# Five graph layers on one core: the probabilities of two attention heads in one copy

## The diff under test

Two heads of a unit, 0 and 1 or 2 and 3, are copied in one transfer of 512 KB. There are two semaphores for the landed copies in place of four. A transfer waits for the exponentials of both of its heads, and for the transposes of both heads two units earlier, which read the same buffer. In SyncE's order head 2 moves from the place behind heads 0 and 1 to that of head 3, one iteration later. The engines' other instructions and their orders are as before.

```diff
-        probs_moved = [sem(f"probs_moved{n}") for n in range(PER_TILE)]
+        probs_moved = [sem(f"probs_moved{n}") for n in range(PER_TILE // 2)]
...
-            def move_probs(u, n):
+            def move_probs(u, pair):
                 if not live(u):
                     return
-                sp.wait_ge(exp_made, heads_per * u + 2 * n + 2)
-                wait(sp, probs_moved[n], 16 * u)
+                heads = slice(2 * pair, 2 * pair + 2)
+                sp.wait_ge(exp_made, heads_per * u + 4 * pair + 4)
+                wait(sp, probs_moved[pair], 16 * u)
                 if live(u - 2):
-                    wait_filled(sp, "t", u - 2, n)
-                sp.dma_start(probs_r[u % 2][:, n].bitcast(F32), probs[u % 2][:, n]).then_inc(probs_moved[n], 16)
+                    for n in range(2 * pair, 2 * pair + 2):
+                        wait_filled(sp, "t", u - 2, n)
+                sp.dma_start(probs_r[u % 2][:, heads].bitcast(F32), probs[u % 2][:, heads]).then_inc(probs_moved[pair], 16)
...
-            for n in range(PER_TILE - 1):
-                move_probs(0, n)
+            move_probs(0, 0)
             load_x(2)
             sp.wait_ge(w_split, mats)
             weights.load(sp, layer + 1)
...
-                move_probs(u, 3)
+                move_probs(u, 1)
                 if masked and g == 1:
                     move_h(b + 2)
-                for n in range(PER_TILE - 1):
-                    move_probs(u + 1, n)
+                move_probs(u + 1, 0)
...
             def exponentials(u, n):
...
-                wait(act, probs_moved[n], 16 * (u - 1))
+                wait(act, probs_moved[n // 2], 16 * (u - 1))
...
             def transpose_probs(u, n):
...
-                pe.wait_ge(probs_moved[n], 16 * (u + 1))
+                pe.wait_ge(probs_moved[n // 2], 16 * (u + 1))
```

## What the kernel has to compute

```python
# masked layer (l1)
scores = einsum('bhqd,bhkd->bhqk', q, k) / sqrt(HD) + beta * adj
scores = where(adj > 0, scores, -9e15)
probs  = softmax(scores, axis=-1)
out    = einsum('bhqk,bhkd->bhqd', probs, v)

# second layer (l2)
a   = einsum('bnhd,bmhd->bhnm', q, k) * SCALE + adj
a   = softmax(where(all(a == 0, -1), -inf, a), axis=-1)
out = einsum('bhnm,bmhd->bnhd', nan_to_num(a), v) @ Wo.T + bo
```

## Baseline

| | |
|---|---|
| time, median of 3 runs | 3163.13 us (3161.14 to 3163.28) |
| the profiled execution: time, span | 3160.16 us, 3158.4 us |
| TensorE (PE) busy | 3036.0 us, 96% of the span |
| its weight loads (PEld) | 2804.0 us, 89% |
| VectorE (DVE), ScalarE (ACT), GpSimd (POOL) busy | 2406.2, 1985.8, 2002.5 us |
| copies of probabilities | 768 issues of 256 KB, 2.8 us median from issue to landing |
| all copies and loads on the dynamic queue | 303024 packets, 469.47 MB |

### Its profile

One profiled execution on the slowest core, in us unless ns is written; L12 is line 12 of the kernel. 1 busy time (PEld: TensorE's weight loads), 2 busy tenths in 40 slices (PEclk: granted clock), 3 DMA queues, 4 the chain that ended last, 5 costly groups with the idle time before them and its releaser, 6 DMA issues. The chain is left out here.

```text
span 3158.4 us, 75330 instructions
## 1 busy us (share of the span) xinstructions
PE 3036.0 (96%) x24768; PEld 2804.0 (89%) x24768; DVE 2406.2 (76%) x8049; ACT 1985.8 (63%) x5779; POOL 2002.5 (63%) x2271
## 2 busy tenths in 40 slices
PE   7999997899999999799999999979999997999998
PEld 7999997788888887688888888869999997999997
DVE  5888887688888887677777777757777775777776
ACT  3444443789889888788888888844444443333332
POOL 4777776344344343577777777747777775666666
PEclk9999999999999999899999999989999998999999
DMA  3222222677777776556555556541222212222222
GB/s 111 92 93 93 92 93 89 210 249 250 252 253 247 253 251 234 189 200 205 205 202 206 196 202 210 190 132 61 68 68 68 68 61 71 92 92 92 92 93 80
DMA packets 303410, 474.28 MB, mean 150 GB/s; under 512 B 24496, under 2 KB 196784, under 8 KB 303024
## 3 DMA queue, kind: packets, MB, share of 16 engines
q1 hardware_dynamic: 303024, 469.47, 44.2%
HBM read 168.17 MB, written 75.50 MB: 77 GB/s over the span
## 5 line engine op out<-in xcount | busy, mean ns | idle before, releaser
L1162 ACT ACTIVATE l_probs<-l_neg_scores,l_neg_max 128x256 f32<-128x256 f32 x1536 | 766.9, 505 | 11.1 <-DVE l_neg_max L1339 6.6
L1339 DVE CUSTOM_DVE_ANT_0 l_neg_scores<-l_s_ps,l_sbias 128x256 f32<-128x256 f32 x1536 | 568.8, 419 | 138.3 <-PE l_s_ps L1541 138.2
L1553 PEld LDWEIGHTS l_m_ps<-l_ident_r,l_probs_r 128*128 128x128 f32 x3072 | 298.7, 141 | 52.4 <-issue 37.9
L1349 DVE COPY l_probs_t<-l_m_ps 128x512 f32<-128x512 f32 x448 | 301.7, 685 | 55.6 <-PE l_m_ps L1553 51.2
L1553 PE MATMUL l_m_ps<-l_ident_r,l_probs_r 128*128 128x128 f32 x3072 | 331.7, 246 | 5.7 <-DMA l_probs_r<-l_probs 5.5
L1035 POOL TENSOR_TENSOR l_fold<-l_neg_scores 128x1024 f32<-128x1024 f32 x96 | 228.0, 2375 | 168.1 <-DVE l_neg_max L1339 163.5
L1162 ACT ACTIVATION_READ_ACCUMULATOR l_probs<-l_neg_scores,l_neg_max 128x1 f32 x1536 | 296.7, 193 | 0.0
L1517 PE MATMUL l_m_ps<-l_ht_hi,l_w_hi 128*128 128x256 f32 x1152 | 225.0, 304 | 2.8 <-DVE l_ht_lo L1315 2.8
L1541 PE MATMUL l_s_ps<-l_qk 32*128 32x256 f32 x3072 | 220.9, 401 | 0.9 <-DVE l_neg_max L1339 0.8
L1541 PEld LDWEIGHTS l_s_ps<-l_qk 32*128 32x128 f32 x3072 | 139.4, 184 | 82.6 <-issue 77.9
L1570 PE MATMUL l_m_ps<-l_probs_t,l_v 128*32 128x256 f32 x3072 | 205.8, 385 | 5.2 <-DVE l_probs_t L1349 2.9
(11 more groups left out here) (276 smaller groups left out, 9073.3 us busy)
## 6 DMA issues: line engine op xcount, KB each, us to landing
l_probs_r<-l_probs SPq DMA_DIRECT2D x768, 256.0 KB, 2.8
graph_adj<-in_adj SPq DMA_DIRECT2D x160, 256.0 KB, 4.3
x<-graph_out SPq DMA_DIRECT2D x96, 384.0 KB, 3.4
graph_x<-x SPq DMA_DIRECT2D x96, 384.0 KB, 4.0
l_h_r<-graph_h SPq DMA_DIRECT2D x62, 384.0 KB, 3.0
graph_x<-in_x SPq DMA_DIRECT2D x32, 384.0 KB, 4.4
l_res<-in_x SPq DMA_DIRECT2D x32, 384.0 KB, 3.8
l_res<-x SPq DMA_DIRECT2D x32, 384.0 KB, 4.5
```

Source lines behind the costliest of these rows:

```text
L1162: nc.scalar.activation(probs[u % 2][:, n, t], neg_scores[u % 2][:, n, t], ACT.Exp, bias=neg_max[b % 2][:, head, t:t + 1], scale=-1.0, accu ...
L1339: nc.vector.tensor_tensor_reduce(neg_scores[u % 2][:, n, t], s_ps[n][:, t], sbias[b % 2][:, t], -scale, LARGE, ALU.add, ALU.min, neg_max[b ...
L1349: nc.vector.tensor_copy(probs_t[u % 2][:, n].rearrange("p k n -> p (k n)"), bank[:]).then_inc(freed, 1)
L1553: done = nc.tensor.transpose(bank[:, at:at + P].bitcast(F32R), probs_r[u % 2][:, n, t, k * P:(k + 1) * P], ident_r[:])
```

## Forecast, written ahead of the run

TensorE was taken to bound the steady part, which gave 0 us; layer starts were allowed 0 to 3 us of cost and 0 to 3 us back from waiting. Forecast 3163 us, range 3153 to 3176.

## Measured

Change in run time: +0.24%.

| | before | after |
|---|---|---|
| time, median of 11 runs each | 3161.00 us (3160.05 to 3163.45) | 3169.04 us (3167.70 to 3171.22) |
| ratio, 95% interval | | 1.0024 (1.0015 to 1.0034) |
| the profiled execution: time, span | 3160.16, 3158.4 us | 3169.36, 3167.6 us |
| issues of copied probabilities, median to landing | 768 of 256 KB, 2.8 us | 384 of 512 KB, 3.4 us |
| packets on the dynamic queue, share of the DMA engines | 303024, 44.2% | 247728, 42.9% |

The change made the kernel 8.0 us slower. Apart from the semaphores that they wait for, the instruction streams of all engines but SyncE are the same in both kernels, so the two traces can be laid side by side. First the windows of the steady parts of both layers, the answer to the earlier trace rows: length, busy PE, PEld, DVE, ACT, POOL, granted clock, DMA share, GB/s.

The account below looks back on a forecast made before the run.

Parts of the forecast that it names:

- TensorE bounds the steady part, and there the sum is 0: Steady part of both attention layers: TensorE busy 200.00 of 200.00 and 250.00 of 250.00 us, so the change moves 0 us.
- The guess for a pair's landing, 5.6 us: Steady part: a 256 KB copy lands in 2.8 us (median); if twice the bytes took twice the time, 5.6 us.
- the leads of 6.4 and 7.2 us: Unit read: 6.43 us from head 1's exponentials ending to head 0's transposes, 7.20 us from head 3's to heads 2 and 3's.
- Each layer's start costs 0 to 3 us in all: Start of each layer: lead is shortest and head 2 goes behind the next layer's weights; 0 to 3 us for both layers.
- the 17.6 us of waiting: Transposes' weight loads stood 17.6 us in all for copied probabilities, over 3072 of them; 0 to 3 us might come back.
- Both layers alike: Layer starts: one allowance of 0 to 3 us was made for both attention layers, without telling them apart.
- The strongest way to slower: Masked layer: crowded pairs landing in 9.2 us make TensorE wait 2.0 us in each of 32 graphs, 64 us.
- the 3227 us: Kernel's end if crowded pairs made TensorE wait 64 us in the masked layer.
- The halved issues are worth nothing: Issuing queue: halving 768 issues to 384 frees it, but it is not on the path, so little to gain.

## Review

### Why the prediction was wrong

**Main cause.** The kernel became 8.0 us slower (3161.00 to 3169.04 us) because of the order that pairing forces on the copies, not because of their size. A kernel with the pairs' order and waits but single transfers of 256 KB took 3168.84 us, and the changed kernel beside it 3168.36, where the kernel before took 3160.44. The largest part that the profiles show is one event. At the start of the second attention layer the copy of head 2 of the first unit now leaves with head 3's, behind the three weight matrices of the next layer, while all DMA engines are full (share 1.03, 345 GB/s). TensorE stands 4.37 us at head 2's transposes, and then runs the next projections at a granted clock of 0.50, the lower of its two levels, for 5.13 us in place of 2.87. From TensorE's first instruction of that layer to its first `mix` it takes 37.00 us in place of 30.57.

That it is this event was tried from three sides, beside which the kernel before took 3162.11 us. With head 2 of the first unit alone put back ahead of the weights, the kernel took 3163.86 us. With the load of the weights put behind the first copies and all pairs kept, it took 3162.13 us. The kernel before with only head 2 of the first unit made late took 3165.89 us. The profiles of all kernels fall into two groups by this stretch, from TensorE's first instruction of the second layer to its first `mix`: 36.35 to 38.78 us in the four where head 2 leaves late behind the weights, 29.65 to 33.06 us in the four where it does not. By the medians the late head 2 costs 3.8 us where it alone was made late, and 6.3 of the 8.0 go where it alone was put back; where the rest arises is not shown. The Trainium skill, in "DMA: Bandwidth & Descriptors", section "Queues, rings and completion order", says that each DMA engine consumes the descriptors of one issuer's ring in their order. The trace agrees: the copy of head 2 that left ahead of the weights landed in 2.4 us, and the one issued at 1299.64 us, behind the weights, landed in 8.4 and was awaited until 1308.12.

**Step by step.**

- *TensorE bounds the steady part, and there the sum is 0.* Right. 88 units of the masked layer took 635.57 us on TensorE before and 635.64 after. The guess for a pair's landing, 5.6 us, was too long (median 3.4), and the leads of 6.4 and 7.2 us that were read held either way.
- *Each layer's start costs 0 to 3 us in all, and up to 3 us may come back from the 17.6 us of waiting.* This is the step that failed. The mechanism was named, head 2 behind the next layer's weights, but its price was set without reading the rows of a layer's start. The second layer's start alone cost 6.43 us: 4.37 of waiting, 5.13 - 2.87 = 2.26 at the lower clock, less the 0.81 us of waiting for head 3 that it replaced. Of the remaining 0.6 us, 0.46 arose ahead of the wait, in the layer's opening. The lower clock had not been thought of. Nothing came back: the waits grew to 27.0 us. The 17.6 us, which the prediction gave to the weight loads, were also not theirs alone: 12.1 us were the weight loads' and 5.5 the matmuls', overlapping in part.
- *Both layers alike.* Not so; the order of TensorE decided. In the masked layer the transposes of heads 2 and 3 follow each other, and TensorE had to wait there for head 3 in any case. Head 2's delay cost nothing, as the kernel before shows at that place:

```profile
575.92 0.53 PE L1553 MATMUL l_m_ps<-l_ident_r,l_probs_r 128*128 128x128 f32 x4
580.96 0.75 PE L1553 MATMUL l_m_ps<-l_ident_r,l_probs_r 128*128 128x128 f32 x4 [4.50 <-DMA l_probs_r<-l_probs]
```

and the kernel after:

```profile
580.32 1.23 PE L1553 MATMUL l_m_ps<-l_ident_r,l_probs_r 128*128 128x128 f32 x8 [2.29 <-DMA l_probs_r<-l_probs]
```

  In the second layer the projections of v and k stand between the two heads. They had covered the wait for head 3; a wait at head 2 comes ahead of them and is covered by nothing.
- *The strongest way to slower: pairs that land 9.2 us after issue, in every graph.* This did not happen in the steady part, and the 3227 us that it gave were far off. Landings of 8.4 and 8.8 us did occur right behind the weights. There the 9.2 us had come from too: they are a copy issued behind the same weights in the kernel before, so the number that was spread over every graph was a price of the layer's start. Between 600 and 1280 us of the masked layer no single copy took over 6.6 us to land before, and no pair over 7.0 after.
- *The end of a layer.* The prediction did not look at it. From the second `mix` of the masked layer to the second layer it took 2.06 us more in the profile and 1.05 in a second profile of the changed kernel; the steady 88 units within it account for 0.07. Before:

```profile
1261.70 0.54 PE L1553 MATMUL l_m_ps<-l_ident_r,l_probs_r 128*128 128x128 f32 x4 [0.22 <-DMA l_probs_r<-l_probs]
1263.11 1.07 PE L1570 MATMUL l_m_ps<-l_probs_t,l_v 128*32 128x256 f32 x16 [0.88 <-ACT l_probs_t L1172]
```

and after:

```profile
1261.38 0.88 PE L1553 MATMUL l_m_ps<-l_ident_r,l_probs_r 128*128 128x128 f32 x8 [0.86 <-DMA l_probs_r<-l_probs]
1263.28 1.93 PE L1570 MATMUL l_m_ps<-l_probs_t,l_v 128*32 128x256 f32 x16 [1.02 <-ACT l_probs_t L1172]
```

  Both heads of the last pair now come after the wait, and `mix` took 1.93 us at a granted clock of 0.50 in place of 1.07 at 1.00. With the last unit's head 2 put back as well as the first unit's, the median fell from 3163.86 to 3161.76 us, but the intervals overlap and the trace shows only 0.5 us of it at that place. How much of the 8 us belongs to the last unit stays open.
- *The halved issues are worth nothing.* Right: 384 issues fewer and 55296 packets fewer brought no time that can be measured.

The same page of the Trainium skill, "DMA: Bandwidth & Descriptors", section "Rules for kernel authors", advises to coalesce many small transfers into one large one, and calls those under 64 KB mostly overhead. No run here shows a gain from doing so at 256 KB: with the order held the same, single copies took 3168.84 us and pairs 3168.36.

### What to carry to other kernels

When two transfers are merged, the earlier one inherits the later one's place in the issue order; look for what the issuer puts between the two, most of all large loads at the start of a stage. A stage whose steady part has a full TensorE can still lose at its start and end, where leads are shortest, so read the rows of those edges before a price is set. A wait that moves ahead of independent work is no longer covered by it; here it cost all of its 4.37 us, and the work behind it ran at a granted clock of 0.50. A slowest landing is worth locating before it is used as a price: here it stood at the very place that the change touched.

### What was not expected of the hardware

- After the waits for head 2, 4.35 to 6.18 us in four profiles, TensorE ran the next projections at the lower clock: three matmuls of 384 columns took 1.16 us in place of 0.68, and in the changed kernel the granted clock was 0.50 over these projections and 0.69 on average in the 10 us that followed the wait. At the masked layer's end it was 0.50 over `mix` as well, after two waits of only 0.86 and 1.02 us.
- One transfer of 512 KB landed in 3.4 to 3.5 us (median), and two of 256 KB in 3.0 each with the same order; the dynamic queue's share of the DMA engines fell from 43.9% (single copies) to 43.1% (pairs), and the time did not follow.
- The kernel before scattered from 3160.05 to 3163.45 us beside the first measurement, and from 3156.84 to 3166.41 beside the later ones. In the profiles, equal code at the start of the second layer differed by about 2 us from one execution to the next (37.00 and 38.78 us in the changed kernel), and so did the wait for its first copies (4.37 and 6.18 us).
